# Second expert layer row tile by row tile, first output tile finished ahead of the weight remainders

**Trace summary.** The page is one execution under the profiler, slowest core; times in us unless marked ns, Lnnn a source line. Parts: engine busy times, 40 slices in busy tenths (PEclk is TensorE's granted clock), DMA queues, the critical chain, the costliest instruction groups (busy, mean ns, idle before and its releaser), DMA issues.

```text
span 1301.7 us, 22530 instructions
## 1 busy us (share of the span) xinstructions
PE 1275.9 (98%) x7435; PEld 1109.5 (85%) x7435; DVE 890.7 (68%) x1622; ACT 731.9 (56%) x1180; POOL 569.2 (44%) x641
## 2 busy tenths in 40 slices
PE   6999999999999999999999999999999999999997
PEld 5888888888888888878888898998899998888996
DVE  6555455554455544566776877988879789797985
ACT  6888742322323323233653776767667766776863
POOL 3334232211222112223433564766657665675751
PEclk9999999999999999999999999999999999999999
DMA  9999955444554444547734867566672786862331
GB/s 353 404 384 394 322 194 144 106 120 119 134 140 116 109 130 125 137 114 226 228 51 117 271 178 213 157 175 201 189 191 61 197 256 171 272 187 56 65 63 27
DMA packets 146517, 231.01 MB, mean 177 GB/s; under 512 B 39520, under 2 KB 78176, under 8 KB 146448
## 3 DMA queue, kind: packets, MB, share of 16 engines
q1 hardware_dynamic: 122016, 175.54, 43.7%
q0 software_dynamic: 24432, 54.59, 17.1%
HBM read 257.83 MB, written 30.96 MB: 222 GB/s over the span
## 4 chain that ended last, share of the span: by engine, by line
PE 89%; DVE 4%; issue 2%; DMA 2%; POOL 1%; ACT 1%; SPq 0%; POOLq 0%; DVEq 0%; ACTq 0%
PE bank L1520 29%; PE bank L1522 28%; PE bank L1521 28%; POOL x_g L726 1%; PE bank L1557 1%; PE bank L1578 1%; PE bank L1529 1%; DMA row_in<-adj_in 1%; DMA w_raw<-we_in 1%; DMA x_g<-xln,row_x 0%; DVE w_lo L1269 0%; PE bank L1671 0%; DVE h_lo L1314 0%; POOL out_rows L813 0%; ACT w_hi L969 0%
## 5 line engine op out<-in xcount | busy, mean ns | idle before, releaser
L1520 PE MATMUL bank<-zs,a_hi 128*128 128x512 f32 x676 | 268.2, 397 | 0.7 <-DVE a_lo L1105 0.7
L1522 PE MATMUL bank<-zs,a_lo 128*128 128x512 f32 x676 | 264.1, 391 | 0.0
L1521 PE MATMUL bank<-zs,a_hi 128*128 128x512 f32 x676 | 263.2, 389 | 0.0
L726 POOL DMA_INDIRECT x_g<-xln,row_x x196 | 226.9, 1158 | 75.1 <-issue 49.3
L1520 PE MATMUL bank<-xe_hi,w_hi 128*128 128x256 f32 x832 | 232.4, 279 | 1.0 <-DVE xe_lo L1282 0.6
L1522 PE MATMUL bank<-xe_hi,w_lo 128*128 128x256 f32 x832 | 229.9, 276 | 0.0
L1521 PE MATMUL bank<-xe_lo,w_hi 128*128 128x256 f32 x832 | 229.9, 276 | 0.0
L1105 DVE TENSOR_TENSOR a_lo<-a_raw,a_hi 128x512 fp32r<-128x512 f32 (+1 forms) x182 | 116.9, 648 | 123.0 <-ACT a_hi L944 122.1
L944 ACT ACTIVATE a_hi<-a_raw 128x512 fp32r<-128x512 f32 (+1 forms) x182 | 108.6, 597 | 154.7 <-PE bank L1522 137.6
L1520 PE MATMUL bank<-w_hi,h_hi 128*128 128x512 f32 x472 | 185.9, 394 | 2.8 <-DVE h_lo L1314 2.8
L979 ACT ACTIVATE w_hi<-w_raw 128x1024 fp32r<-128x1024 f32 x124 | 129.6, 1059 | 99.8 <-PE bank L1522 93.3
(11 more groups left out here) (224 smaller groups left out, 2291.6 us busy)
## 6 DMA issues: line engine op xcount, KB each, us to landing
w_raw<-we_in SPq DMA_DIRECT2D x248, 512.0 KB
row_in<-adj_in SPq DMA_DIRECT2D x52, 832.0 KB, 6.9
a_raw<-adj_t_in SPq DMA_DIRECT2D x156, 256.0 KB, 3.1
x_in<-x_in SPq DMA_DIRECT2D x52, 256.0 KB, 4.8
be_sb<-be_in POOLq DMA_DIRECT2D x31, 256.0 KB, 6.1
out_rows<-x_in POOLq DMA_DIRECT2D x26, 256.0 KB, 4.0
xln<-x_n POOLq DMA_DIRECT2D x26, 256.0 KB, 4.7
a_raw<-adj_t_in SPq DMA_DIRECT2D x26, 128.0 KB, 3.8
```

The source lines that it names most:

```text
L726: pool.indirect_dma_start(out=x_g[:, b, jj, g * PW:(g + 1) * PW], out_offset=None, in_=xln_part[:, :], in_offset=bass.IndirectOffsetOnAxis ...
L1520: pe.matmul(dst, a_h, b_h, start=start, stop=False)
L1521: pe.matmul(dst, a_h, b_l, start=False, stop=False)
L1522: return pe.matmul(dst, a_l, b_h, start=False, stop=stop)
```

**Old kernel.**

| what | value |
|---|---|
| time, median of 3 runs | 1308.14 us (1305.1 to 1309.99) |
| the profiled execution's own time | 1303.33 us |
| its span | 1301.7 us |
| TensorE (PE) busy | 1275.9 us, 98% |
| TensorE weight loads (PEld) busy | 1109.5 us, 85% |
| VectorE (DVE) busy | 890.7 us, 68% |
| ScalarE (ACT) busy | 731.9 us, 56% |
| GpSimd (POOL) busy | 569.2 us, 44% |
| share of TensorE in the chain that ended last | 89% |

**Task.**

```python
# layer 0, x is (3327, 512), E = 8 experts, D = 512, H = 1024
x = x + gnn(layernorm(x), adj, w)          # two matmuls, elu
xf = layernorm(x)
gate_weights = softmax(relu(xf @ gw1 + gb1) @ gw2 + gb2)
top_w, top_idx = top_k(gate_weights, 2);  top_w = softmax(top_w)
combine = zeros((T, E)).at[arange(T)[:, None], top_idx].add(top_w)
for e in range(E):
    h = gelu(xf @ we1[e] + be1[e], approximate=False)
    y = h @ we2[e] + be2[e]
    out = out + combine[:, e:e + 1] * y
x = x + out
```

**Modification.** In large steps TensorE finishes row tile 0 over all eight blocks k, and then does row tile 1; before, both tiles took each block in turn. The waits for the second weights' remainders and for the parts of h are made in the pass of tile 0, and `w2_used` is signalled in the pass of tile 1. VectorE adds the bias to tile 0 and weighs it ahead of the remainders of the next step's second weights. Steps 0 and 1, which are written out, keep the old order on TensorE, and so do small steps. Step 2 takes the new order on TensorE alone, its VectorE program being written out.

```diff
-            def finish_step(st, nxt=None):
+            def finish_step(st, nxt=None, first=0):
 
                 last = tiles_of(st.small) - 1
-                for jj in range(last + 1):
+                for jj in range(first, last + 1):
                     add_bias(st, jj)
                     if jj < last or nxt is None or not nxt.small:
                         weigh(st, jj)
...
                     if nxt is not None:
                         xe_rest(nxt)
+                if not st.small:
+                    add_bias(st, 0)
+                    weigh(st, 0)
                 if new:
                     for m in range(3):
                         w2_rest(nxt, m)
-                finish_step(st, nxt)
+                finish_step(st, nxt, 0 if st.small else 1)
                 if new and not nxt.small:
                     w2_rest(nxt, 3)
...
             def outward(st, k, tiles):
 
-                if k % 2 == 0:
+                if k % 2 == 0 and tiles[0] == 0:
                     pe.wait_ge(w2_lo_done, 4 * st.set + k // 2 + 1)
                     pe.wait_ge(h_lo_done, 4 * st.n + k // 2 + 1)
                 for jj in tiles:
...
                     if k == HC - 1:
                         last.then_inc(ye_ready, 1)
-                    elif k % 2 and jj == tiles[-1]:
+                    elif k % 2 and jj == tiles_of(st.small) - 1:
                         last.then_inc(w2_used, 1)
...
                 pe.wait_ge(yw_done, st.row)
-                for k in range(HC):
-                    outward(st, k, range(tiles_of(st.small)))
-                    if st.small and k == 1:
-                        turn_small(st, 3)
+                for jj in range(tiles_of(st.small)):
+                    for k in range(HC):
+                        outward(st, k, range(jj, jj + 1))
+                        if st.small and k == 1:
+                            turn_small(st, 3)
```

**Predicted.** TensorE was taken to bound the kernel, with hardly any waiting to win back. The sum was 1308.1 + 9.5 (large steps after small ones) + 2.5 (step two) - 1 (step ends) = about 1319 us, range 1309 to 1328 us.

**Effect.** Run time went up by 1.4%.

The changed kernel took 1323.38 us (median of 4 runs, 1322.57 to 1326.02); the kernel before took 1307.33 us beside it. The ratio is 1.0138, with a 95% interval of 1.0119 to 1.0156: about 16 us, or 1.4%, slower. The span of the profiled execution is 1321.1 us, against 1301.7 us.

What follows compares the result with a forecast made beforehand.

Steps and rivals of the forecast that it cites:

- all three terms: Second half of the kernel: 9.5 us lost after small steps, 2.5 us lost in step two, 1 us given back at step ends.
- the microsecond given back: Ends of steps: VectorE adds bias to tile 0 and weighs it earlier, so less crowding there returns 1 us.
- The bound: Where the change acts: TensorE busy all 50 us of a 50 us stretch, second-half h_lo waits only 2.8 us.
- The six steps: Large steps after a small one: TensorE waits for late third and fourth h_lo, some 1.6 us each, about 9.5 us.
- Step two: Step where VectorE also makes the schedule between h_rest calls: may lose up to 4.1 us more, taken at 2.5 us.
- The way to the other side: Large step ends: freed VectorE reaches h_lo early, deadlines met, step-start waits vanish, 1306 us; over 0.5% faster given 3%.

**Why the prediction was right, and where its sizes were off.**

**The cause, settled by the runs.** The change made the kernel 16 us slower (1.0138) because TensorE, the engine that bounds it, needs the later parts of h sooner. In layer two of a large step, 48 matmuls 0.227 us apart, the third and fourth pair of h's remainder (h_lo, made by VectorE) were needed after 24 and 36 matmuls, and are now needed after 12 and 18. TensorE's waits on h_lo in the second half rose from 2.8 us to 15.1 us. They are in seven steps only: step two, and the six large steps after a small one, where VectorE is behind. With the old order put back in those six steps the kernel took 1309.68 us against 1304.6 us before (1.0033); with it put back in steps two and three, 1316.36 us against 1304.02 us (1.0105); with it put back in all eight, 1303.04 us against 1304.02 us (0.9994). And with TensorE's new order kept, but h_lo made 2.0 us earlier in the six steps, by moving two VectorE transposes behind it, the kernel took 1311.09 us (1.0057). So in the six steps it is the deadline against VectorE's lateness, and not the order of the banks or the later weight splits, that costs the time. For step two this rests on the trace and on the old order giving the time back.

**How well the sum held.** The forecast of 1319 us was 11 us of loss, and 16 us were measured. The mechanism is the one predicted, but all three terms erred to the same side: 9.5 us were 14.5 us, 2.5 us were 4.05 us, and the microsecond given back did not come. The range, up to 1328 us, was wide enough for that.

**The bound.** The prediction said that TensorE is busy throughout and that waits of 2.8 us are all that could be won. That held. From step four on, the sixteen large steps that do not follow a small one take 21.95 us before and after the change. They have room, but in one place little: in step 14 of the kernel before, the fourth pair is ready 15.15 us after the step's start, where the new order needs it after 15.1 us, and in the run with the old order in the six steps alone, where this pair came 0.2 us later, step 14 lost 0.39 us. The trace with the old order in all eight steps lacks even the two small waits of before, of 0.5 and 0.8 us in steps 21 and 25 (1.8 us with what follows them). Single traces cannot tell whether that is more than chance, and the times do not show it as a gain (0.9994, 0.9985 to 1.0003).

**The six steps, predicted 9.5 us (1.6 us each).** These are the large steps after a small one. The prediction worked out one of them: the third pair 1.2 us late against its new deadline, the fourth 0.3 us more, and 0.1 us for starting again. The mechanism, the steps and the pairs were right; the size was too small, 14.5 us in the traces. Four steps lost 1.85 to 1.93 us. In step 13 TensorE's start on the third pair comes 1.41 us and its start on the fourth 0.23 us later than its pace would have it, and each is followed by a distance of 0.34 us and not 0.23 us. The 1.41 us is more than the 1.2 us of the prediction, which took layer two to start near 913.6 by counting back from the end of the last matmul; its first matmul starts at 913.38, since a matmul lasts longer than the distance between two.

The other two, steps 21 and 25, lost 3.66 and 3.32 us. The prediction read one step and multiplied it by six. In these two the first weights for the following step land late as well. ScalarE waits 0.73 us for a quarter in step 21, and VectorE, whose program has the remainder of that quarter ahead of the third pair, waits 1.09 us for ScalarE:

```profile
1080.46 1.06 ACT L969 ACTIVATE w_hi<-w_raw 128x1024 fp32r<-128x1024 f32 x1 [0.73 <-DMA w_raw<-we_in]
...
1081.55 1.23 DVE L1269 TENSOR_TENSOR w_lo<-w_raw,w_hi 128x1024 fp32r<-128x1024 f32 x1 [1.09 <-ACT w_hi L969]
```

Late quarters there are not new: before the change they cost these two steps 0.8 and 1.1 us already, two of the three waits that the prediction had in its rows. Now TensorE's wait for the third pair grows to 2.4 and 2.5 us, and after it the clock falls. Stretches of 2 us behind the wait of step 21, TensorE alone (stretch, its length, TensorE busy, granted clock, DMA share, GB/s):

```profile
1086.00:1088.00 2.00, 2.00 (x7) 0.67 1.03 392
1088.00:1090.00 2.00, 2.00 (x6) 0.50 1.05 375
1090.00:1092.00 2.00, 2.00 (x10) 0.98 0.78 210
```

The counts are of matmuls under way in the stretch: 6 at the low clock, 10 near the full one. The starts are 0.43 us apart and not 0.23 us:

```profile
1088.13 0.63 PE L1525 MATMUL bank<-w_hi,h_lo 128*128 128x512 f32 x1
1088.55 0.63 PE L1523 MATMUL bank<-w_hi,h_hi 128*128 128x512 f32 x1
1088.98 0.63 PE L1524 MATMUL bank<-w_lo,h_hi 128*128 128x512 f32 x1
```

What this alone costs can be read from the run with the old order in steps two and three. Its step 21 has the same wait, 2.37 us against 2.36 us, but the clock stayed at 1.00, and the step took 24.97 us and not 26.38 us: 1.4 us for the clock.

**Step two, taken at 2.5 us with 4.1 us as its bound.** It was the bound: 4.05 us. In this step VectorE also makes the schedule between the parts of h, and it ends the fourth h_lo at a time that TensorE's order does not change (21.81 us after the step's start before, 21.79 us after the change); the old order then has 12 matmuls left and the new one 30, and the 18 between them take 4.1 us. The guess of 2.5 us had no row behind it, while the 4.1 us followed from counting. The trace of the changed kernel at this place:

```profile
694.13 0.47 PE L1523 MATMUL bank<-w_hi,h_hi 128*128 128x512 f32 x1 [1.66 <-DVE h_lo L1314]
...
699.45 0.47 PE L1523 MATMUL bank<-w_hi,h_hi 128*128 128x512 f32 x1 [3.69 <-DVE h_lo L1314]
```

The prediction did not see step three. With the old order in step two alone the kernel stayed at 1323.29 us (1.0132), since step three, still in the new order, then met the late transfer of the first weights that the schedule names and grew by 4.2 us. Only both together gave the time back.

**The microsecond given back for less crowded step ends.** The prediction took 1 us off because VectorE adds the bias to tile 0 and weighs it earlier. It did not come: small steps take 12.2 us in both kernels. The early bias and weight do help inside the new order, where the weight remainders come late: without them the small steps take 12.5 to 12.6 us and the kernel 1331.81 us (1.0206). They pay for a part of what the new order costs VectorE, and no gain beyond that shows.

**The way to the other side.** The prediction's strongest rival had VectorE freed early enough to meet the new deadlines, at 1306 us. In step 13 the third pair was ready 15.14 us after the step's start and 15.16 us before the change, so this did not happen. VectorE gets no head start from the step ahead: early in the small step 12 it waits 0.59 us for TensorE in both traces. Its backlog is what the small step's program leaves: six weight remainders of 1.2 us each run one behind the other from the start of step 13 on, ahead of its first pair. That pair is ready 9.7 us after the step's start in both traces, against 5.3 us in step 10. The change left this as it was.

**What to carry to other kernels.**

A change of loop order on the engine that bounds the kernel moves deadlines even where it moves no work: for each operand made by another engine, count how many instructions stand ahead of its first use, before and after, and hold that against the time at which it is ready. Do so in the most crowded step and not in the ordinary one, and look at every such step, since one with a late transfer besides can lose twice as much. And before crediting a step with a delay, see what the next step waits for: a transfer with a fixed landing time can take back all that was saved ahead of it.

**What the runs showed of the hardware.**

TensorE's granted clock fell from 1.00 to 0.50 behind single waits in the middle of a stage that is otherwise full. It fell after waits of 2.36 and 2.50 us in the changed kernel and stayed low for about 3 us, but not after waits of 1.2 us. 0.50 is the lower of the clock's two levels, 1.2 GHz of 2.4 GHz. The length of the wait alone does not decide it: in step 21 the clock fell after 2.15 us in the run with the old order in step two alone, and it stayed at 1.00 after 2.37 us in the run with the old order in steps two and three and after 3.07 us in the run that kept VectorE's old program. Step two, with its waits of 1.66 and 3.69 us, kept its clock in the profiled execution of the changed kernel and took 28.8 us. In the traces of three of the experiments, with the same two waits, the clock fell, in two of them while TensorE still waited for the second time and in one just behind it, and the step took 30.5, 31.2 and 31.4 us. So the same wait can cost 1.6 to 2.6 us more in another execution. The run with the old order in the six steps, from the end of step two's second wait on:

```profile
702.00:704.00 2.00, 1.14 (x3) 0.50 0.06 9
704.00:706.00 2.00, 2.00 (x7) 0.50 0.06 2
706.00:708.00 2.00, 2.00 (x6) 0.50 0.14 4
```

The Trainium skill, "TensorE: Matmul & The Clock Gate", section "Back-to-back issue gap", gives N / 1.2 ns cold and N / 2.4 + 2.5 ns warm for the isolated gap between two matmuls of N columns, which works out to 427 ns and 216 ns for 512 columns. The traces agree for the lower level (0.43 us) and show 0.227 us at the upper one, in a stream in which every matmul has its own weight load, 5% more than the page; the figure of the traces is the one used here. For streams of weight load and matmul the same section gives about 131 ns at 512 columns; this kernel's layer two is such a stream, and its matmuls start no closer than 0.22 us apart.
